# One block for a fused adaLN layer: routing moved into the shared tiles, routed tiles read by gathers

**Profiler page.** The page is one execution under the profiler, slowest core; times in us unless marked ns, Lnnn a source line. Parts: engine busy times, 40 slices in busy tenths (PEclk is TensorE's granted clock), DMA queues, the critical chain, the costliest instruction groups (busy, mean ns, idle before and its releaser), DMA issues.

```text
span 1136.9 us, 32417 instructions
## 1 busy us (share of the span) xinstructions
PE 1041.9 (92%) x10824; PEld 959.3 (84%) x10825; DVE 777.0 (68%) x1833; ACT 634.2 (56%) x1638; POOL 518.2 (46%) x1186
## 2 busy tenths in 40 slices
PE   5997889999999999628999999999999999999995
PEld 5886577777777777518999999999999999999995
DVE  5995698898888898475454454446676677576653
ACT  4664678888788888425343343335354455355432
POOL 5663268788787888752332233232213223122101
PEclk9998899999999999859999999999999999999998
DMA  6998996676666767803411111111414432342110
GB/s 188 315 315 294 347 329 198 195 210 192 191 196 198 206 194 228 261 26 146 157 46 46 46 56 37 46 56 39 149 57 155 151 133 82 145 140 73 44 52 28
DMA packets 153314, 169.51 MB, mean 149 GB/s; under 512 B 9632, under 2 KB 142752, under 8 KB 153248
## 3 DMA queue, kind: packets, MB, share of 16 engines
q1 hardware_dynamic: 141728, 129.83, 37.6%
q0 software_dynamic: 11520, 38.84, 9.2%
HBM read 113.56 MB, written 55.08 MB: 148 GB/s over the span
## 4 chain that ended last, share of the span: by engine, by line
PE 52%; DVE 1%; DMA 1%; issue 0%; POOL 0%; ACT 0%; POOLq 0%; DVEq 0%
PE gu_ps L485 11%; PE gu_ps L483 11%; PE gu_ps L484 11%; PE y_ps L1404 6%; PE y_ps L1405 6%; PE y_ps L1406 6%; PE e_h_ps L1376 1%; DMA w_raw<-in_W 1%; DVE w_lo L1333 1%; DVE a_lo L1320 0%; POOL out_dram L1239 0%; POOL w_raw L1135 0%; DVE a L1326 0%; ACT w_hi L1304 0%; DVE gated_y L1355 0%
## 5 line engine op out<-in xcount | busy, mean ns | idle before, releaser
L483 PE MATMUL gu_ps<-e_h_hi,w_lo 128*128 128x256 f32 x1152 | 320.2, 278 | 4.9 <-DVE a L1326 3.0
L485 PE MATMUL gu_ps<-e_h_hi,w_hi 128*128 128x256 f32 x1152 | 319.4, 277 | 0.0
L484 PE MATMUL gu_ps<-e_h_lo,w_hi 128*128 128x256 f32 x1152 | 319.2, 277 | 0.0
L115 POOL TENSOR_TENSOR scrap<-scrap 128x1 f32<-128x1 f32 x339 | 71.5, 212 | 512.8 <-DVE x_rows L1362 354.2
L1296 ACT ACTIVATE gelu<-gu_ps 128x256 f32<-128x256 f32 x288 | 110.0, 382 | 323.4 <-PE gu_ps L485 323.4
L483 PEld LDWEIGHTS gu_ps<-e_h_hi,w_lo 128*128 128x128 f32 x1152 | 216.8, 188 | 6.2 <-DVE a L1326 3.2
L1326 DVE TENSOR_TENSOR a<-gelu,gu_ps 128x256 f32<-128x256 f32 x288 | 120.7, 419 | 146.2 <-ACT gelu L1296 144.8
L484 PEld LDWEIGHTS gu_ps<-e_h_lo,w_hi 128*128 128x128 f32 x1152 | 217.0, 188 | 0.0
L485 PEld LDWEIGHTS gu_ps<-e_h_hi,w_hi 128*128 128x128 f32 x1152 | 216.9, 188 | 0.0
L1404 PE MATMUL y_ps<-w_hi,a_lo 128*128 128x256 f32 x576 | 162.8, 283 | 0.5 <-DVE a_lo L1320 0.5
L1405 PE MATMUL y_ps<-w_lo,a_hi 128*128 128x256 f32 x576 | 159.4, 277 | 0.0
(11 more groups left out here) (204 smaller groups left out, 2663.8 us busy)
## 6 DMA issues: line engine op xcount, KB each, us to landing
k_stack<-qk_scratch SPq DMA_DIRECT2D x128, 256.0 KB, 3.7
w_raw<-in_W POOLq DMA_DIRECT2D x24, 1024.0 KB, 7.4
qk_scratch<-qk_hilo SPq DMA_DIRECT2D x16, 1024.0 KB, 4.7
q_stack<-qk_scratch SPq DMA_DIRECT2D x128, 128.0 KB, 3.5
v_win<-v_scratch SPq DMA_DIRECT2D x32, 400.0 KB, 5.0
x_sorted_scratch<-zeros SPq DMA_DIRECT2D x2, 3225.0 KB, 15.8
v_scratch<-v_rows SPq DMA_DIRECT2D x16, 400.0 KB, 2.9
h_sorted_scratch<-zeros SPq DMA_DIRECT2D x2, 3200.0 KB, 13.7
```

The costliest lines, as they stand in the source:

```text
L483: nc.tensor.matmul(out, l_lo, r_hi, start=(i == 0), stop=False)
L484: nc.tensor.matmul(out, l_hi, r_lo, start=False, stop=False)
L485: last = nc.tensor.matmul(out, l_hi, r_hi, start=False, stop=(i == n - 1))
```

**Starting point.**

| what | value |
|---|---|
| time, median of 3 (lowest to highest) | 1140.75 us (1138.88 to 1142.68) |
| the profiled execution's own time, and its span | 1138.68 us, 1136.9 us |
| busy share of the span: PE, DVE, ACT, GpSimd (POOL) | 92%, 68%, 56%, 46% |
| PE busy in 470 to 480, 480 to 490, 490 to 500, 500 to 510, 510 to 520 us | 5.71, 2.79, 1.09, 1.09, 8.72 us |
| PE busy from 800 to 1100 us | 299.63 us |
| gelu instructions, 8 in a tile | 288, so 36 tiles, of which 16 are shared and 20 routed |
| DMA_INDIRECT of out_dram, median from issue to landing | 2.4 us |
| w_raw load of 1024 KB on GpSimd's queue, median from issue to landing | 7.4 us |

**Reference program.**

```
mod = silu(c) @ wmod                       # six rows of 256 for each of 2 batches
h = layernorm(x) * (1 + ca) + sa           # x: 2 x 2048 x 256, so 4096 tokens
x = x + ga * (window_attention(h) @ Wo.T)  # 16 heads of 16, causal window of 128
h = layernorm(x) * (1 + cb) + sb
shared = (gelu(h @ w1s) * (h @ w2s)) @ w3s # 256 -> 1024 -> 256, every token
e = argmax(h @ Wg)                         # one of 8 experts for each token
routed = (gelu(h @ W1[e]) * (h @ W2[e])) @ W3[e]
x = x + gb * (shared + routed)
```

**Patch.** All three blocks become one, and every loop of attention is written out. Keys and values are loaded once for each chunk. The shared weights are loaded in the first chunk and split in twelve pieces between the quads of chunks 2 to 4; the first shared tile's steps are interleaved with the last three steps of the chunk pipeline, and later steps run gate, up and down products of neighbouring steps in turn. Routing is done on VectorE and TensorE between steps of the shared tiles: GpSimd scatters token numbers into a table with room for 4096 of each expert. The sorted tables of h and x, and their scatters, are gone: a routed tile gathers its rows of h and x from tables in token order, by indirect DMAs that GpSimd issues. The core of the diff, with the bodies of a routed tile:

```diff
 # SyncE, routed tile i, before
-                    sp.wait_ge(s["h_transposed"], i + 1)
-                    load_rows(sp, g, dram, "h_sorted" if routed or last else "h_rows", at)
-                    if routed:
-                        sp.wait_ge(s["x_rows_free"], i)
-                        sp.dma_start(x_rows[:], dram["x_sorted"][ds(x_at, TILE), :].rearrange(
-                            "(s p) d -> p s d", p=P)).then_inc(s["x_in"], 16)
 # GpSimd, routed tile i, after
+        def body(i, slot, nxt, e, first):
+            at = pool.snap(pool.to_reg(e * (T // P) + (i - first) * SUB))
+            pool.wait_ge(s["h_transposed"], i)
+            apart_on_pool(nc, g, 9)
+            nc.gpsimd.tensor_copy(index_h[:], g.ids[:, ds(at, SUB)]).then_inc(s["index_h_ready"], 1)
+            pool.wait_ge(s["index_h_ready"], i)
+            apart_on_pool(nc, g, 10)
+            gather("h_rows", index_h, rows, "rows_in")
+            pool.wait_ge(s["x_ready"], i)
+            apart_on_pool(nc, g, 11)
+            scatter()
+            pool.wait_ge(s["x_rows_out"], SUB * 16 * i)
+            apart_on_pool(nc, g, 12)
+            nc.gpsimd.tensor_copy(index_x[:], index_h[:]).then_inc(s["index_x_ready"], 1)
+            pool.wait_ge(s["index_x_ready"], i)
+            apart_on_pool(nc, g, 13)
+            pool.wait_ge(g.x_mid_ready, 1)
+            apart_on_pool(nc, g, 14)
+            gather("x_mid", index_x, x_rows, "x_in")
+            if nxt is not None and (not isinstance(nxt, int) or nxt + 1 < E):
+                pool.wait_ge(s["lo_split"], nxt + 1)
+                apart_on_pool(nc, g, 15)
+                load_next_weights(pool, nxt + 1)
 # TensorE, routed tile i, after
+            for j in range(KF):
+                if j == 0:
+                    pe.wait_ge(s["h_ready"], i)
+                pe.wait_ge(s["mul_done"], KF * i + j + 1)
...
+            transpose_h(i + 1)     # waits for rows_in of tile i + 1
+            pe.wait_ge(s["y_used"], i)
+            for k in range(KF):
+                pe.wait_ge(s["a_ready"], KF * i + k + 1 + 4)
...
 # ScalarE and VectorE, attention and shared steps k, after
+            if k in SPLIT_AT:
+                n = SPLIT_AT.index(k)
+                if n == 0:
+                    act.wait_ge(g.shared_in, 48)
+                nc.scalar.activation(columns(g.w_hi[0][:], n), columns(g.shared_raw[:], n), ACT.Copy
+                                     ).then_inc(s["hi_split"], 1)
...
+            if k == ROUTE_AT:
+                choose(0)
+            if k == ROUTE_AT + 2:
+                find_slots(0)
+            if k == ROUTE_AT + 4:
+                find_bounds()
 # TensorE, the same steps, after
+            if i is not None:
+                gate_and_up(i, j)
+            if j == TURN and i:
+                turn_tile(i + 1)
+            if f >= 2 and f - 2 < KF * STEPS:
+                down(*divmod(f - 2, KF))
```

More of the change, by code:

```diff
@@ L54 @@
 QUADS = H // 4
-LOOPED = ((3, 15), (19, 28))
+FIRST_TILE = QUADS * CHUNKS
+LAST_STEP = FIRST_TILE + KF * STEPS + 3
+SPLIT_AT = tuple(range(2 * QUADS, 2 * QUADS + 12))
+SPLIT_NEXT = tuple(range(FIRST_TILE + 4 * KF, FIRST_TILE + 5 * KF))
+ROUTE_AT = QUADS * (CHUNKS + 3)
+IDS_AFTER = 7
+IDS_AT = FIRST_TILE + IDS_AFTER * KF
+ROUTED = ((0, CHUNKS),)
+TURN = 4
+KRING = 4
+FIRST_LOADS = {STEPS - 3: (0,), STEPS - 1: (1, 2)}
 class OwnOrder:
@@ L77, with __init__ @@
 class Tensors:
-    def __init__(self, nc, stack):
-        self.nc, self.stack = nc, stack
+    def __init__(self, nc, stack, sems):
+        self.nc, self.stack, self.sems, self.taken = nc, stack, sems, 0
     def sb(self, name, shape, dtype=F32):
+        size = mybir.dt.size(dtype)
+        for n in shape[1:]:
+            size *= n
+        self.taken += -(-size // 32) * 32
         return self.stack.enter_context(self.nc.sbuf_tensor(name, shape, dtype))
@@ L169, in pool_later @@
         order(nc.gpsimd.memset(zeros[:], 0.0))
+        order(nc.gpsimd.memset(g.k_stack[:, :, KRING - 1].bitcast(F32), 0.0))
+        order(nc.gpsimd.memset(g.v_win[:, KRING - 1], 0.0))
+        order(nc.gpsimd.memset(g.ahead[:], 1.0))
+        order(nc.gpsimd.memset(g.ones[:], 1.0))
+        order(nc.gpsimd.memset(g.held_before[:], 0.0))
+        for e in range(E):
+            order(nc.gpsimd.memset(g.less_eight[:, e:e + 1], float(e - E)))
+            order(nc.gpsimd.memset(g.starts[:, e:e + 1], float(e * T)))
         order(nc.gpsimd.tensor_copy(g.identb[:], g.ident[:]))
@@ L297, in body @@
                          v_rows[:, u].rearrange("p s h c -> p s (h c)")).then_inc(v_out[u], 16)
[L298 to L301, removed]
+            for c in FIRST_LOADS.get(last, ()):
                 sp.wait_ge(qk_out[c // 2], 16 * 2)
@@ L541, in attend @@
+             "counted", "tile_h_transposed", "tile_h_hi", "scattered_all", "listed_in", "listed_cast", "list_turned", "bounds_ready")
     s = {n: t.sem("a_" + n) for n in names}
[L542 to L556, removed]
@@ L558, in within, with steps, tile_step, inside @@
-    def within(c, back=0, ahead=0):
-        return not isinstance(c, int) or back <= c < CHUNKS + back - ahead
+    QUADS_ALL = QUADS * CHUNKS
+    def steps():
+        for k in range(LAST_STEP):
+            yield (k, *divmod(k, QUADS))
+    def tile_step(k):
+        return divmod(k - FIRST_TILE, KF) if 0 <= k - FIRST_TILE < KF * STEPS else (None, None)
     def live(n):
-        return not isinstance(n, int) or 0 <= n < last_n
+        return 0 <= n < QUADS_ALL
+    def inside(c, back=0):
+        return back <= c < CHUNKS + back
@@ L578, in sync @@
             sp.wait_ge(g.v_out[u], 16 * (STEPS // 2 + 1))
[L580 to L587, removed]
+        sp.sem_inc(s["stores_landed"], 1)
+        for c in range(CHUNKS + 3):
+            r = c % RING
+            if c + RING < CHUNKS:
@@ L599, in body @@
[L599 to L609, removed]
@@ L611, in pool @@
-    def pool(pool):
[L613 to L617, removed]
-        OWN = 9
[L620 to L625, removed]
+            if c + RING - 1 < CHUNKS:
+                at_least(sp, s["pv_done"], QUADS * c)
+                load_values(sp, g, dram, c + RING - 1)
@@ new lines, in sync @@
+            if c == 0:
+                load_weights(sp, g.shared_raw, dram["w1s"], dram["w2s"], dram["w3s"], g.shared_in)
+            if inside(c, 3):
+                sp.wait_ge(s["h_ready"], c - 2)
+                sp.dma_start(dram["h_rows"][(c - 3) * P:(c - 2) * P, :], h[:, r, :]).then_inc(h_out[r], 16)
+        sp.wait_ge(s["logits_used"], CHUNKS)
+        for i in range(2, STEPS + 1):
+            if i < STEPS:
+                if i == 2:
+                    for r in range(RING):
+                        sp.wait_ge(h_out[r], 16 * ((CHUNKS - 1 - r) // RING + 1))
+                at_least(sp, s["tile_h_transposed"], i - 2)
+                sp.dma_start(g.rows[:], dram["h_rows"][i * TILE:(i + 1) * TILE, :].rearrange("(s p) d -> p s d", p=P)
+                             ).then_inc(rows_of_tile, 16)
+            if i == 2:
+                sp.wait_ge(s["pv_done"], QUADS_ALL)
+                load_weights(sp, g.raw_next, *(dram[n][0] for n in ("W1", "W2", "W3")), g.next_in)
+            if i == IDS_AFTER:
+                sp.wait_ge(s["scattered_all"], 1)
+                sp.dma_start(listed[:], dram["table"].rearrange("(a p n) o -> p a (n o)", p=P, n=P)
+                             ).then_inc(s["listed_in"], 16)
+            store_shared(sp, i - 2)
@@ L664, in modulate @@
             assert order.n == 1
-        def body(c, r, turn, batch):
-            for p in range(QUADS):
-                k = QUADS * c + p
-                if live(k - 1):
-                    select_prev(c if p else c - 1, (p - 1) % QUADS, k - 1, (r + p + 2) % RING)
-                if p == 1 and within(c, back=3):
-                    modulate(c, r, turn, (c - 3) // (CHUNKS // B) if isinstance(c, int) else batch)
-                if p == 2 and within(c, back=2):
-                    rstd_first(c)
-                if p == 3 and within(c, back=2):
-                    rstd_rest(c)
@@ L678, in pool, with scatter_tokens @@
-        chunks(body, pool)
+        def scatter_tokens(c):
+            nc.gpsimd.indirect_dma_start(
+                out=dram["table"][:, :], out_offset=bass.IndirectOffsetOnAxis(ap=g.slots[:, c:c + 1], axis=0),
+                in_=g.number[:, c:c + 1], in_offset=None).then_inc(s["scattered"], 16)
+        pool.wait_ge(g.pad_out, 16 * 3)
+        for k, c, p in steps():
+            if live(k - 1):
+                select_prev(k - 1)
+            if p == 1 and inside(c, 3):
+                modulate(c)
+            if p == 2 and inside(c, 2):
+                rstd_first(c)
+            if p == 3 and inside(c, 2):
+                rstd_rest(c)
@@ L740, in scalar, with keep_modulation @@
-        chunks(body, act)
+        def keep_modulation(q):
+            half, b = divmod(q, 2)
+            bank = o_ps if b else rows_ps
+            act.wait_ge(s["rows_done"], q + 1)
```

(300 more changed lines are left out.)

1137 lines of the change are left out of this document (491 added, 646 removed).

**After the run.** Slower: a run takes 15.9% more time than it did.

The changed kernel takes 1323.74 us (median of 4 runs, 1317.16 to 1337.14), the kernel before 1139.82 us; the ratio is 1.159 (95% interval 1.1533 to 1.1647). The profiled execution of the changed kernel took 1317.16 us, its span is 1315.6 us (1136.9 before).

| stretch | before | after | difference |
|---|---|---|---|
| start to the end of the first shared tile | 535.01 us | 496.76 us | -38.25 |
| the other 15 shared tiles | 251.71 us | 293.67 us | +41.96 |
| 20 routed tiles | 340.04 us | 513.68 us | +173.64 |
| from there to the end | 10.14 us | 11.49 us | +1.35 |

A forecast was written before the change was run, and what follows sets the result against it. TensorE was taken to bound both expert stages, except for the hole between attention and the shared tiles. Terms: 1141 - 30 + 52 + 75 + 5 = 1243 us, lowered to 1234 for possibly cheaper gathers; range 1185 to 1280.

The forecast's parts named there:

- the sum: Whole kernel: 1141 - 30 net gain + 52 and 75 stalls in routed tiles + 5 clock = 1243 us.
- the order of GpSimd's work: Routed tiles: next tile's h, gathered behind the finished tile's scatter and the x_mid gather, lands after PE wants it.
- 14 ordinary tiles: Routed tiles: h lands at about +13, PE ready at about +9.5; 3.5 to 4 us stall each, 52 us.
- six first tiles of an expert: Routed tiles: split wait and 3 MB of weights delay h to +20.5 or +23.5; 11 to 14 us each, about 75.
- The clock: Routed tiles: idle of PE may lower its clock as in the hole; 5 us added.
- routing counted as free: Shared tiles: routing put inside other work, with no cost of its own in the sum.
- About 35 us back: Between attention and shared tiles: routing and weight split inside other work, shared tile 0 in the tail, return about 35 us.
- the hole between attention and the shared tiles: Before the shared tiles: PE busy 19.4 of 50 us from 470 to 520 us, at half clock in two slices.
- gathers might be cheaper than scatters: Routed tiles: gather times were counted from scatters; possibly cheaper gathers were the reason to go somewhat below 1243 us.
- The splits in attention: Busy attention chunks: the weight splits add some 6 us, leaving a net gain of about 30.

**Why the forecast had the side right and the size wrong.**

The forecast was slower by about 93 us, 1234 in all, with 1280 as the upper bound; the time rose by 184 us, to 1323.74. In the profiled executions the rise is 178.7 us: 173.64 in the 20 routed tiles, where the sum had 132, and 41.96 in the 15 shared tiles behind the first, where it had nothing, against 38.25 that came back ahead of them (30 in the sum).

- **The main cause was named rightly: the order of GpSimd's work.** The forecast said that the next tile's h, which GpSimd now gathers behind the scatter of the finished tile, the gather of x and, in six tiles, the wait for the split and 3 MB of weights, comes after TensorE wants it. TensorE waited 137.6 us for these rows in 20 tiles. With only the h gather moved ahead of the rest, the kernel fell from 1323.74 to 1160.36 us and that wait was gone.
- **The sizes of this wait were near: 127 us were counted.** For the 14 ordinary tiles 52 us stood in the sum and 42.9 were measured (about 3 each). For the six first tiles of an expert the sum had 75, and 94.7 were measured (15.4 to 16.2 each): the h landed 25.3 to 27.1 us after the finished tile and not 20.5 to 23.5. With SyncE issuing the weights the kernel took 1260.55 us, so the weights' place in GpSimd's order was worth 63.2 us.
- **The clock was mis-sized.** The sum had 5 us for it. The stops brought the granted clock down between its levels of 2.4 and 1.2 GHz: behind one of 15.4 us it was 0.54 of the full clock in the 10 us in which TensorE took up work again. Over the routed stage it was 0.88, and 1.00 with the h gather ahead. The same 2959 matmuls kept TensorE busy 374.25 and 350.57 us, a difference of 23.7.
- **The step that failed: routing counted as free once it stood between the shared tiles.** "About 35 us back" from the hole between attention and the shared tiles came: the first shared tile ended 38.25 us earlier. It was given back at once, as the other 15 shared tiles took 41.96 us more. Routing's 32 scatters, which write 4096 token numbers of 4 bytes, are issued over 41 us, and the DMA engines are 95% busy at 15 GB/s in 20 us of that. ScalarE stood still for 16.38 us, and the third shared tile took 41.6 us where the kernel before takes 16.8. With 30 of the 32 scatters left out that tile took 18.4, the 15 tiles 25.0 less, and the kernel 1296.89 us, 26.9 less. Another 6.8 us lie in the second shared tile, 23.9 us instead of 17.1, also without the scatters; TensorE has 190 matmuls there instead of 153, those of the routing among them. The hole was priced, and what came to lie under the shared tiles was not.
- **By which path the scatters stop the engines is open.** ScalarE waited for a signal of TensorE that came 6.9 us after the last matmul that could raise it had ended by its record. Instructions that come late were the first guess: the Trainium skill, "Runtime: NRT & Kernel Launch", section "Instruction fetch mechanics", says that a sequencer fetches its program in 16 KiB blocks over a DMA queue of its own, and that this is mostly hidden. The trace agrees on the size (70 packets, 1.15 MB, 16 KB each); whether it was hidden here no run shows. One packet took 10.2 us instead of 1.0, but it started 2.5 us after ScalarE's stop had ended.
- **A slower pace of TensorE was not forecast.** Its wait-free tiles take 17.5 us where the kernel before mostly takes 16.78. Over the 20 routed tiles that makes 12.3 us (352.3 with the h gather ahead, 340.0 before), and about 8 over eleven of the shared ones. Its cause is open (last section).
- **The sum was lowered without ground.** It came to 1243, and 1234 was given because gathers might be cheaper than scatters. The x gather was no cheaper: 2.8 us from issue to landing in the median, against 2.5 for the scatters.
- **The splits in attention can't have cost much, as said.** The stretch from the first to the last product with the previous chunk's values went from 342.4 to 345.9 us, with all other changes to attention in it; 6 had been forecast for the splits. No run has them alone.

With the h gather moved ahead the kernel is complete and takes 1160.36 us, 1.7% more than before. With 30 scatters left out as well it takes 1132.39, 0.7% less than before, but that leaves most tokens off their expert's list. So filling the hole has not yet been shown to pay: the 36 us gained on the way to the first shared tile are mostly spent on routing in the second tile and on the slower pace.

**What to carry to other kernels.**

When a load moves to another engine, write down that engine's order and ask for each transfer how late the engine reaches it: a prefetch that stands behind the result of the tile before isn't a prefetch, and a bulk load ahead of it makes it worse, on another queue too. Price the DMA traffic that work brings along when it is put "between" other work, and not by its bytes alone: 16 KB scattered as 4096 elements of 4 bytes cost about 25 us here. A stop also costs clock behind it: here 24 us on top of 138. And look at single packets before reading a cause from their mean.

**What was not expected of the hardware.**

Two things. The scatters of 4 bytes stopped engines that don't use their data, by a path that is open, and slowed transfers that have nothing to do with them: SyncE's packets of about 1 KB took 0.62 us each from 515 to 565 us, while the scatters ran (47.7% of 16 engines over 50 us for 613 packets), and 0.06 us with 30 of the 32 left out (9.7%, 1360).

And matmuls of the same shape run at two paces at the same granted clock of 1.00. Twenty in a row in a routed tile (first and last shown), first in the kernel before, then in the changed kernel with the h gather moved ahead:

```profile
907.77 0.28 PE L484 MATMUL gu_ps<-e_h_lo,w_hi 128*128 128x256 f32 x1
...
909.92 0.28 PE L485 MATMUL gu_ps<-e_h_hi,w_hi 128*128 128x256 f32 x1
```

```profile
907.19 0.28 PE L499 MATMUL s_ps<-s_h_lo,w_hi 128*128 128x256 f32 x1
...
909.43 0.28 PE L500 MATMUL s_ps<-s_h_hi,w_hi 128*128 128x256 f32 x1
```

That is 2.15 and 2.24 us for 19 steps, 0.1132 and 0.1179 us each. The kernel before has the slower pace too: in part of its first shared tile, from 787 to 849 us, and for some 12 us each from 872 and from 940 us; it goes back to the faster one in the middle of a tile. The changed kernel has the faster one in its expert stages for 3.8 us alone, behind a stop (844.7 to 848.5), and not at all with the h gather ahead. No run here tells why.
